# Softmax denominators from VectorE sums of the exponentials, a third PSUM bank for dense tiles, and a new order of the dense tiles

## What was changed

The multiplication of P by ones is left only for blocks on the diagonal. For the other units VectorE adds the two P blocks into a bf16 tile `psum` (128 x 1024): one addition in the first unit of a pair, two in each later one, and TensorE multiplies `psum` by ones once for each pair of heads. The next exponential into a block of P waits for the addition that read it too. The denominators no longer own a bank: there are three dense banks (`ND`), and from the first diagonal unit of a pair until the reciprocal they hold one of them. `rec` keeps three buffers (`NC`) and `rb` goes from three to two (`NB`). The lists of dense tiles are reordered, the opening one so that 36 tiles of the spans 0 and 1 run before attention, where 24 of span 0 did.

```diff
-NB = 3
+NB = 2
+NC = 3
+ND = 3
+FIRST = [("Q1", 0), ("K1", 0), ("Q1", 1), ("K1", 1), ("K0", 0), ("K0", 1), ("Q0", 0), ("Q0", 1),
+         ("V0", 0), ("V0", 1), ("V1", 0), ("V1", 1)]
+FIRST_ALONE = 36
...
-    if g == 0:
-        return [(st, 1) for st in START for _ in range(4)]
+    if g < 1:
+        early = [(st, span) for st, span in FIRST for _ in range(4)]
+        return early[:FIRST_ALONE] if g < 0 else early[FIRST_ALONE:] + [(st, 2) for st in ("K0", "K1") for _ in range(4)]
...
+    if g == 1:
+        return v0 + v1 + o + q0[:3] + beside(t, q0[3:] + q1)
     if n == G:
-        return f + rv + own_q + o + own_k[:3] + pairs(t, own_k[3:] + own_v) + of(p, "F " * 8 + "RV " * 8)
+        return f + rv + own_q + own_k[:3] + o + own_k[3:] + own_v[:1] + beside(t, own_v[1:]) + of(p, "F " * 8 + "RV " * 8)
     if n % NSP == 0:
-        return f + own_q + rv + own_k + own_v + o + q0[:2] + pairs(t, q0[2:] + q1) + k0 + k1 + v0 + v1
+        return f + own_q + rv + own_k + own_v + o + q0[:3] + beside(t, q0[3:] + q1) + k0 + of(p, "F " * 8)
     if n % NSP == NSP - 1:
-        return f + rv + k0 + o + q0 + t[:2] + v0[:1] + t[2:4] + v0[1:2] + t[4:] + v0[2:]
+        return f + rv + k0 + v0[:1] + o + q0[:3] + beside(t, v0[1:] + q0[3:])
     if g % NSP == 0:
-        return f + rv + k0 + k1 + v0 + o + q0 + q1[:2] + pairs(t, q1[2:] + v1)
-    return f + rv + k0 + k1 + o + q0 + q1 + pairs(t, v0 + v1)
+        return own_v0 + own_v + own_k + rv + k0 + k1 + v0 + o + q0 + beside(t, q1 + v1)
+    return f + rv + k0 + k1 + o + q0[:3] + beside(t, q0[3:] + q1 + v0 + v1)
...
         for k, j, d, q0, n in blocks(i):
             add(("exp", k), {"ACT": 0.06 + 2 * n / 1150},
-                [("scores", i)] + ([("attended", (k - NP) // 2)] if k >= NP else []), prio=1)
+                [("scores", i)] + ([("attended", (k - NP) // 2)] if k >= NP else [])
+                + ([("sum", (k - NP) // 2)] if k >= NP and not on_diagonal((k - NP) // 2) else []), prio=1)
+        else:
+            add(("sum", i), {"DVE": 1.5 if j else 0.75}, [("exp", 2 * i), ("exp", 2 * i + 1)] + before, prio=2.5)
...
-        DEN = ps("DEN", 512)
-        DB = [ps(f"DB{i}", 512) for i in range(2)]
+        DB = [ps(f"DB{i}", 512) for i in range(ND)]
...
+            def denominators(i, b):
+                g, t, _ = UNITS[i]
+                out = bank[b]
+                first = i == FIRSTDIAG[g, t]
+                terms = [(P[:, 1024 * (k % NP):1024 * (k % NP) + 1024], d, q0) for k, _, d, q0, _ in blocks(i)]
+                if first:
+                    if g % NSP:
+                        pe.wait_ge(*at["sum", i - 1])
+                        terms.insert(0, (psum[:], -1, 0))
+                for e, (p, d, q0) in enumerate(terms):
...
+                                mi = nc.tensor.matmul(out=out[r:r + 32, lo - 256 * m:256], lhsT=ones[:],
+                                                      rhs=p[:, o + lo:o + 256 * m + 256], start=begin, stop=d == 2 * m + 1)
...
+                if on_diagonal(i):
+                    mi = denominators(i, den_bank[g, t])
...
+            def add_up(i):
+                g, t, j = UNITS[i]
+                n_pair = NPAIR * g + t
+                ve.wait_ge(*at["exp", 2 * i + 1])
+                p = [P[:, 1024 * (k % NP):1024 * (k % NP) + 1024] for k in (2 * i, 2 * i + 1)]
+                if j == 0:
+                    if n_pair:
+                        ve.wait_ge(*at["attended", FIRSTDIAG[pair(n_pair - 1)]])
+                    nc.vector.tensor_tensor(out=psum[:], in0=p[0], in1=p[1], op=ALU.add).then_inc(sem["summed"], 1)
+                    return
+                ve.wait_ge(*at["sum", i - 1])
+                summing[0] += 1
+                nc.vector.tensor_tensor(out=psum[:], in0=psum[:], in1=p[0], op=ALU.add).then_inc(sem["summing"], 1)
+                ve.wait_ge(sem["summing"], summing[0])
+                nc.vector.tensor_tensor(out=psum[:], in0=psum[:], in1=p[1], op=ALU.add).then_inc(sem["summed"], 1)
```

More of the change, by code:

```diff
@@ L74, in of, with beside @@
         return [(st, span) for st in text.split()]
-    def pairs(ts, side):
-        return [it for two in zip(ts, side) for it in two] + ts[len(side):] + side[len(ts):]
-    if g == 0:
-        return [(st, 1) for st in START for _ in range(4)]
+    def beside(ts, side):
+        first, ts = ts[:1], ts[1:]
+        return first + [it for two in zip(ts, side) for it in two] + ts[len(side):] + side[len(ts):]
+    if g < 1:
+        early = [(st, span) for st, span in FIRST for _ in range(4)]
+        return early[:FIRST_ALONE] if g < 0 else early[FIRST_ALONE:] + [(st, 2) for st in ("K0", "K1") for _ in range(4)]
     f, rv = (of(r, "F " * 8), of(r, "RV " * 16)) if r >= 0 else ([], [])
@@ L82, in step_stages @@
     k0, k1, q0, q1, v0, v1 = [of(n, st * 4) for st in ("K0 ", "K1 ", "Q0 ", "Q1 ", "V0 ", "V1 ")]
-    own_k, own_q, own_v = [of(g, st * 4) for st in ("K1 ", "Q1 ", "V1 ")]
+    own_k, own_q, own_v, own_v0 = [of(g, st * 4) for st in ("K1 ", "Q1 ", "V1 ", "V0 ")]
+    if g == 1:
+        return v0 + v1 + o + q0[:3] + beside(t, q0[3:] + q1)
     if n == G:
-        return f + rv + own_q + o + own_k[:3] + pairs(t, own_k[3:] + own_v) + of(p, "F " * 8 + "RV " * 8)
+        return f + rv + own_q + own_k[:3] + o + own_k[3:] + own_v[:1] + beside(t, own_v[1:]) + of(p, "F " * 8 + "RV " * 8)
     if n % NSP == 0:
-        return f + own_q + rv + own_k + own_v + o + q0[:2] + pairs(t, q0[2:] + q1) + k0 + k1 + v0 + v1
+        return f + own_q + rv + own_k + own_v + o + q0[:3] + beside(t, q0[3:] + q1) + k0 + of(p, "F " * 8)
     if n % NSP == NSP - 1:
-        return f + rv + k0 + o + q0 + t[:2] + v0[:1] + t[2:4] + v0[1:2] + t[4:] + v0[2:]
+        return f + rv + k0 + v0[:1] + o + q0[:3] + beside(t, v0[1:] + q0[3:])
     if g % NSP == 0:
-        return f + rv + k0 + k1 + v0 + o + q0 + q1[:2] + pairs(t, q1[2:] + v1)
-    return f + rv + k0 + k1 + o + q0 + q1 + pairs(t, v0 + v1)
+        return own_v0 + own_v + own_k + rv + k0 + k1 + v0 + o + q0 + beside(t, q1 + v1)
+    return f + rv + k0 + k1 + o + q0[:3] + beside(t, q0[3:] + q1 + v0 + v1)
 def dense_work():
-    steps = {-1: [it for st in START for it in stage_tiles(st, 0)]}
+    steps, left = {}, {}
     stages = [(st, 0) for st in START]
-    left = {}
-    for g in range(G):
+    for g in range(-1, G):
         steps[g] = []
@@ L104, in dense_work @@
                 left[key] = stage_tiles(*key)
-                if g:
+                if key not in FIRST:
                     stages.append(key)
@@ L172, in before_in_slot, with on_diagonal @@
     return slot_of(n) if n < len(START) + RING else n - RING
+FIRSTDIAG = {(g, t): i - 1 for (g, t), i in LASTUNIT.items()}
+def on_diagonal(i):
+    g, t, j = UNITS[i]
+    return j >= 4 * (g % NSP)
 def blocks(i):
@@ L262, in plan @@
     seen = {"T": 0, "R": 0, "F": 0}
-    bank_reader = {b: None for b in range(6)}
-    nbanks = [2]
+    bank_reader = {b: None for b in range(ND + 4)}
+    nbanks = [ND]
+    den_bank = {}
     turn = [0]
@@ L296, in plan @@
                     add(("xtq", qq), {"POOL": 0.55}, [], mb=0.5)
+            if (n, q) == (2, 0):
+                add(("xt", 1), {"POOL": 0.55}, [], mb=2.0)
             add(("wq", n, q), {"POOL": 0.55}, [], mb=0.5)
-    add(("xt", 1), {"POOL": 0.55}, [], mb=2.0)
     every = [("wq", n, q) for n in range(len(START)) for q in range(4)]
@@ L448, in scores_finished @@
             add(("exp", k), {"ACT": 0.06 + 2 * n / 1150},
-                [("scores", i)] + ([("attended", (k - NP) // 2)] if k >= NP else []), prio=1)
-        if blocks(i)[0][2] >= 0:
+                [("scores", i)] + ([("attended", (k - NP) // 2)] if k >= NP else [])
+                + ([("sum", (k - NP) // 2)] if k >= NP and not on_diagonal((k - NP) // 2) else []), prio=1)
+        if on_diagonal(i):
             add(("mask", i), {"DVE": 0.52}, [("exp", 2 * i), ("exp", 2 * i + 1)], prio=0)
+        else:
+            j = UNITS[i][2]
+            n = NPAIR * UNITS[i][0] + UNITS[i][1]
+            before = [("sum", i - 1)] if j else [("attended", FIRSTDIAG[divmod(n - 1, NPAIR)])] if n else []
+            add(("sum", i), {"DVE": 1.5 if j else 0.75}, [("exp", 2 * i), ("exp", 2 * i + 1)] + before, prio=2.5)
         if i == LASTUNIT[LAST, 3]:
@@ L467, in attended_finished @@
         add(("u", g, t), copy, [("attended", i), before(NU, "scale")], prio=1)
[L468 removed]
+        add(("recip", g, t), {"DVE": 1.77}, [("attended", i), before(NC, "spread")], prio=3)
         add(("spread", g, t), {"SP": 0.6 * 8}, [("recip", g, t), before(NB, "scale")], mb=0.3)
@@ L479, in plan @@
             mine = [k for k in span if UNITS[k][0] == g]
-            att.append((g + (i - mine[0]) / len(mine), [("S", i)] + ([("P", i - LAG)] if m >= LAG else [])))
+            att.append((g + 0.95 * (i - mine[0]) / len(mine), [("S", i)] + ([("P", i - LAG)] if m >= LAG else [])))
         g += 1
@@ L496, in att_cost @@
             if what == "S":
```

(112 more changed lines are left out.)

## The computation

```python
scores = einsum('bhqd,bhkd->bhqk', q, k) / sqrt(d_k) + mask     # causal, d_k = 64
attn = softmax(scores, axis=-1)
out = einsum('bhqk,bhkd->bhqd', attn, v)
x = layernorm(x + out.transpose(0, 2, 1, 3).reshape(b, s, -1) @ Wo.T)

x_prev = x shifted by one token
xr = mu_r * x + (1 - mu_r) * x_prev;  xk = mu_k * x + (1 - mu_k) * x_prev
x = layernorm(x + sigmoid(xr @ W_r.T) * (square(relu(xk @ W_k.T)) @ W_v.T))
```

## The kernel as it stood

| | before |
|---|---|
| median of 3 runs | 1317.98 us (1312.04 to 1481.84) |
| the profiled execution | 1312.11 us, span 1310.7 us on the slowest core |
| TensorE matmul busy | 1222.4 us (93%) |
| VectorE busy | 618.0 us (47%) |
| ScalarE busy | 733.5 us (56%) |
| GpSimd busy | 355.6 us (27%) |
| granted TensorE clock, mean of a core | 0.979 to 0.989 |

### Its profile

One profiled execution on the slowest core, in us unless ns is written; L12 is line 12 of the kernel. 1 busy time (PEld: TensorE's weight loads), 2 busy tenths in 40 slices (PEclk: granted clock), 3 DMA queues, 4 the chain that ended last, 5 costly groups with the idle time before them and its releaser, 6 DMA issues.

```text
span 1310.7 us, 46295 instructions; the slowest of 8 cores (1289.7 to 1310.7 us)
## 1 busy us (share of the span) xinstructions
PE 1222.4 (93%) x19268; PEld 609.7 (47%) x19268; DVE 618.0 (47%) x910; ACT 733.5 (56%) x1005; POOL 355.6 (27%) x477
## 2 busy tenths in 40 slices
PE   6988998899999999979999997999998998999897
PEld 2445544444444444435655453544444443444354
DVE  0023446254653535421746363552667243643696
ACT  1344656556666777763325453556656665776331
POOL 4002115401261112303215411253116301242162
PEclk9998999999999999999999898999999998999999
DMA  9995346847322372215474437442461326522212
GB/s 141 223 267 135 119 117 183 187 130 231 125 78 79 131 251 106 83 42 171 162 229 150 142 115 242 141 115 80 136 238 60 113 75 234 207 78 75 93 61 113
DMA packets 55355, 185.29 MB, mean 141 GB/s; under 512 B 11888, under 2 KB 28144, under 8 KB 39920
## 3 DMA queue, kind: packets, MB, share of 16 engines
q0 software_dynamic: 19152, 117.45, 31.4%
q1 hardware_dynamic: 36000, 64.89, 15.4%
HBM read 157.39 MB, written 31.46 MB: 144 GB/s over the span
## 4 chain that ended last, share of the span: by engine, by line
PE 73%; DMA 10%; ACT 4%; issue 3%; POOL 3%; DVE 3%; SPq 3%; DVEq 0%; ACTq 0%; POOLq 0%
PE DB L801 46%; PE S L876 9%; PE PVb L894 9%; DMA rb<-rec 4%; PE DEN L916 4%; PE S L801 3%; ACT P L992 3%; SPq L1281 3%; DMA xk<-wv 2%; DMA x<-x 2%; DMA y<-x 1%; PE DB L860 1%; DVE rec L1054 1%; POOL ring L1169 1%; POOL krelu L1214 0%
## 5 line engine op out<-in xcount | busy, mean ns | idle before, releaser
L992 ACT ACTIVATE P<-S 128x1024 bf16<-128x1024 f32 (+3 forms) x640 | 538.6, 894 | 187.2 <-PE S L876 186.6
L801 PE MATMUL DB<-xT,ring 128*32 128x512 bf16 (+1 forms) x3200 | 217.7, 383 | 12.6 <-DMA xT<-xt 11.5
L876 PE MATMUL S<-QO,Kt 64*128 64x512 bf16 (+3 forms) x1280 | 179.2, 352 | 22.3 <-ACT P L992 21.9
L894 PE MATMUL PVb<-P,Vt 128*32 128x512 bf16 (+3 forms) x2560 | 179.0, 356 | 9.3 <-ACT u_s L1023 4.7
L1037 DVE TENSOR_TENSOR P<-P,tri_s 128x512 bf16<-128x512 bf16 x128 | 67.0, 523 | 233.7 <-ACT P L992 233.4
L1229 POOL TENSOR_TENSOR QO<-u_s,rb 128x512 bf16<-128x512 f32 x63 | 83.0, 1318 | 337.0 <-DMA rb<-rec 328.9
L1165 POOL DMA_DIRECT2D ring<-wscr x88 | 52.1, 592 | 376.1 <-PE DB L801 339.7
L801 PEld LDWEIGHTS DB<-xT,ring 128*32 128x32 bf16 (+1 forms) x3200 | 113.2, 97 | 84.5 <-issue 21.6
L801 PE MATMUL DB<-ring,QO 128*32 128x512 bf16 (+1 forms) x1816 | 115.5, 386 | 14.5 <-DVE x L1073 13.0
L801 PE MATMUL DB<-xk,ring 128*32 128x512 bf16 (+1 forms) x1856 | 117.4, 387 | 7.4 <-DVE xk L1114 5.9
L916 PE MATMUL DEN<-P,ones 128*32 128x256 bf16 (+1 forms) x2244 | 120.5, 269 | 3.2 <-issue 1.6
(11 more groups left out here) (126 smaller groups left out, 1199.5 us busy)
## 6 DMA issues: line engine op xcount, KB each, us to landing
ring<-wscr POOLq DMA_DIRECT2D x88, 1024.0 KB, 6.3
rb<-rec SPq DMA_DIRECT2D x504, 32.0 KB, 3.3
x<-x SPq DMA_DIRECT2D x28, 512.0 KB, 8.6
y<-x SPq DMA_DIRECT2D x28, 512.0 KB, 6.6
wscr<-ring SPq DMA_DIRECT2D x12, 1024.0 KB, 7.5
xT<-xt POOLq DMA_DIRECT2D x6, 1024.0 KB, 12.8
ring<-wq POOLq DMA_DIRECT2D x8, 256.0 KB, 19.3
ring<-wk POOLq DMA_DIRECT2D x8, 256.0 KB, 18.9
```

What stands on the lines that cost most here:

```text
L801: mi = nc.tensor.matmul(out=out[r:r + w], lhsT=lhs[:, r:r + w], rhs=rhs, start=(cch == 0), stop=(cch == NCH - 1))
L876: mi = nc.tensor.matmul(out=S[k % 2][:, 512 * hh:512 * hh + n], lhsT=Kt[r, T * t + 128 * j:T * t + 128 * j + 128], rhs=QO[g % 2][r, SPW * ...
L894: nc.tensor.matmul(out=PVb[r:r + 32, q0:SPW], lhsT=Vt[:, D * j + 128 * t + r:D * j + 128 * t + r + 32], rhs=P[:, o:o + n], start=j == 0, s ...
L992: nc.scalar.activation(out=P[:, p0:p0 + 1024].rearrange("p (h w) -> p h w", w=512)[:, :, 0:n], in_=S[k % 2][:].rearrange("p (h w) -> p h w ...
```

## Timing with the edit

Change in run time: -0.69%.

The kernel after takes 1306.58 us (median of 7 runs), the kernel before 1315.29 us beside it: a ratio of 0.9931, 95% interval 0.9907 to 0.9954. That is 9 us faster; 1278 us was forecast, with a range from 1262 to 1300 us. In some executions the cores of one die ran at a lower granted clock and the time was some per cent longer; the ratios are of the other executions.

The account below looks back on a forecast made before the run. The prediction took TensorE to bound the kernel: 1315 us, less 37 net of matmul work, plus 5 for new waits, less 5 for waits won back by banks and opening, gave 1278 us, range 1262 to 1300.

Parts of the forecast that it names:

- the 5 us that were allowed for waits: Allowance of 5 us for waits brought by VectorE's additions, mainly P blocks waiting for their addition in span 3.
- 37 us for the products: Net TensorE saving: 42 us of ones products off the diagonal removed, 5 us of products of the sum added.
- 5 us for the bank and the opening: TensorE waits won back, 5 us, by the third bank, the later need of the denominators' bank, and the opening.
- The product's own size: On TensorE, the ones product of a unit off the diagonal was put at 0.22 us.
- The length of an addition: On VectorE, one addition of 1024 bf16 columns was put at 0.7 us, all 336 at 235 us.
- the rival with slow additions: Additions take 1.2 us, VectorE needs 209 us in each of spans 3 and 7, exponentials wait; about 1325 us.
- 165 us of work in 183 us: VectorE in span 3: some 103 us busy plus 62 us for 88 additions, within about 183 us left; tight.

## Review

### Why the prediction was wrong

**The main cause.** The change saves what it was to save on TensorE, and more with the third bank, and loses most of it to the additions on VectorE, which cost 42 to 50 us, not the 5 us that were allowed for waits. Four kernels show it, all with the new lists of dense tiles:

| | ones product of every unit, two dense banks | ones product once a pair, three dense banks |
|---|---|---|
| no additions, or on 64 of 1024 columns | 1312.27 us (none) | 1261.29 us (64 columns) |
| additions on all columns | 1361.13 us | 1306.58 us |

Read by their ratios to the kernel before, the additions cost 0.038 (50 us) with the products in place and 0.032 (42 us) without them. (The kernel with additions on 64 columns leaves most terms out of the denominators; its TensorE work is that of the kernel after.) On the slowest cores of these four, the cost is 25 to 32 us more idle time of TensorE and an estimated 20 to 21 us lost at half clock (half of TensorE's busy time there).

**What bounds the kernel.** The prediction said that TensorE bounds it and that matmul time removed shortens it almost one for one. That held in the table above: taking the products out, together with the third bank, gave 0.037 (49 us) where there were no long additions, and 0.043 (57 us) beside them. The forecast had 37 us for the products and 5 us for the bank and the opening. The product's own size was right: the unit cycle in span 3 went from 3.03 to 2.81 us, and TensorE's work at full clock fell by an estimated 40 us. The rest came with the banks and the order that the planner could make from them; these were not taken apart. The new lists alone gave nothing measurable (ratio 0.9982, 0.9943 to 1.0021).

**The length of an addition.** It was put at 0.7 us, and the rival, in which the exponentials wait for the additions, at 1.2 us. On the slowest core the 232 additions that no GpSimd instruction overlaps took 0.68 us on average, 0.70 at most; the 104 that one overlaps took 0.98 us. VectorE's busy time went from 618.0 to 847.7 us, where the forecast comes to 853 us. And no exponential of this core waited for an addition. So the rival with slow additions did not happen. The Trainium skill, page "VectorE: DVE Perf Modes", section "Side-by-side: where the cycles go for N=2048 bf16", gives a 16-bit operation with two tensors two elements per cycle; this trace agrees, with a median of 0.69 us for 1024 bf16 columns, as for a copy of 512 f32 columns.

**The step that failed** is the price of this work on VectorE: the 5 us for waits measured 42 to 50 us. The prediction looked for it in span 3, as a question of throughput: 165 us of work in 183 us, tight but enough. In span 3 it was enough: TensorE stayed 98% busy at full clock. But VectorE also carries a chain that TensorE waits for: residual sum, statistics, application of the first layer norm, then the T tiles and the feed-forward behind them. The planner gave an addition the priority 2.5 and the statistics 5.5, so ready additions went first, in a stretch where VectorE was busy 18 of 20 us (340 to 360 us), and in span 1 the time from the last O tile to the first T tile became 22.2 us, where the same lists without additions have 9.0 us. For most of that time TensorE had only units left. Units without dense tiles between them keep TensorE waiting for their exponentials: the scores' wait went from 21.9 to 37.8 us. (With every product kept and the additions made it was 25.5 us; there 19 of the 32 us of added idle time were waits for VectorE itself.) And in eight of the nine rows of three or more such units the clock fell: 54 us at half clock became 102 us over the kernel. With the first norm put ahead of the additions, same work, the time in span 1 was 12.0 us and the kernel took 1294.80 us, 14 us better by the ratios. So the delayed norm is one path of the cost, worth some 14 of the 42 us, give or take 7. What carries the rest was not separated; the rows of units left in that kernel stand behind the T tiles, where the next VectorE steps, the token mixes, also yield to the additions by their priority (4.0 and 4.6), but that was not tried.

**Late engine or fixed order?** Mostly the order. When the additions were cut to 64 columns but every engine kept the order that had been planned around the long ones, the kernel took 1298.55 us; when the planner knew that they are short, 1261.29 us. Only about 9 of the 42 us are VectorE being late while the kernel runs (give or take 6, by the two intervals). The rest was decided by the plan, which answered the long additions by putting units where dense tiles had been.

**The clock as a cause of its own.** It was thought possible that the removed products had kept the clock up. Over the whole kernel they do not: with every product kept and the additions made, the dies' clock was 0.968, as low as the 0.965 without them, and without long additions it was 0.986 with the products and 0.981 without. The clock fell in eight of the nine rows of units of the kernel after, and in one of four before. But the number of rows does not give the price: the new lists alone have eight rows too, with 29 units, and a clock of 0.986. What makes the clock fall in one row and not in another was not shown. The Trainium skill, page "TensorE: Matmul & The Clock Gate", section "Part 1: The HAM clock gate (the "warmup" mystery)", says that the clock has two levels, chosen by how busy TensorE has lately been; the windows agree, with 1.00 in the first part of the row of units at 358 us and 0.50 from 366.6 us on.

### What to carry to other kernels

Before moving work to an engine that is half idle, follow what that engine hands to the bottleneck, and ask what the new work will stand in front of: a mean load of 65% says nothing about a chain of short steps that has to pass through it, nor about the 20 us in which it was 90%. Where a planner fixes the order, the priority of the new work is part of its price, and a run with the work cut short in the same order and in a new one tells the cost of the order from that of the engine. Look at the clock as well as at the waits: here it was some 20 of the 42 to 50 us.

### What the hardware showed that was not expected

The clock fell without a long pause of TensorE. In the row of units of the kernel after from 358.2 us no single wait before the fall was over 0.88 us, and TensorE was busy 5.16 of 8.4 us. A row of seven units in the kernel before, with the products in it, went through at full clock, as its window shows:

```profile
567.00:585.00 18.00, 11.45 (x174) 4.72 (x168) 3.52 (x5) 12.85 (x15) 1.26 (x1) 1.00 0.07 16
```

So did one of seven units with the new lists alone (10.4 of 16.1 us busy). But with both the additions and every product the clock fell in a row of four, after 5.5 us in which TensorE was busy 3.3. Whether the products made the difference in the rows of seven was not tested by itself.

The other surprise is how long an addition can last beside GpSimd. The two longest of the slowest core took about 4 us, each while GpSimd made four multiplications in a row:

```profile
1033.59 4.04 DVE L1128 TENSOR_TENSOR psum<-psum,P 128x1024 bf16<-128x1024 bf16 x1
...
1034.04 4.50 POOL L1297 TENSOR_TENSOR kact<-krelu 128x512 bf16<-128x512 f32 x4
```

The split into 0.68 us without a GpSimd instruction beside it and 0.98 us with one is the same on all eight cores (0.97 to 0.99 with one); no run changed GpSimd's work to test it. A narrow addition is dear for its width: undisturbed, 64 columns took 0.19 us, where 1024 columns, sixteen times as wide, took 0.68 us.
